# A fused macaron block: the pair swap and the rotation of the next head's queries one unit later

### What does this kernel compute?

```
def _rope(x):                      # angles: position times frequency
    x1 = x[..., 0::2]; x2 = x[..., 1::2]
    rot = jnp.stack([x1 * cos - x2 * sin, x1 * sin + x2 * cos], axis=-1)
    return rot.reshape(x.shape)

def attn(x, Wq, Wk, Wv, Wo):       # 2048 positions, 16 heads of 128, 4 kv heads
    q, k, v = ...                  # x @ W.T, split into heads
    q = _rope(q); k = _rope(k)
    k = jnp.repeat(k, 4, axis=1); v = jnp.repeat(v, 4, axis=1)
    scores = jnp.einsum('bhqd,bhkd->bhqk', q, k) / sqrt(128)
    scores = jnp.where(causal, -inf, scores)
    out = jnp.einsum('bhqk,bhkd->bhqd', softmax(scores), v)
    return merge_heads(out) @ Wo.T

def ffn(x, w1, w2, w3):            # weights quantized to -1, 0, 1; width 5632
    return bitlinear(sigmoid(bitlinear(x, w1)) * bitlinear(x, w2), w3)

x = x + 0.5 * ffn(layernorm(x), w1, w2, w3)
x = x + attn(layernorm(x), Wq, Wk, Wv, Wo)
x = x + 0.5 * ffn(layernorm(x), w1, w2, w3)
```

### What does the change do?

Three conditions move by one unit: the place of Qp in the list of accumulator users, its matmul on TensorE, and the rotation (three operations) on VectorE. In unit 2 Qp now stands ahead of V and K; in unit 3 the rotation stands behind the eviction of that unit's scores. With the list, the neighbours of every user change: `Q AV Qp O V AV O` of a head becomes `Q AV O Qp V AV O`.

```diff
@@ build_program, acc_keys
                 if u == 0 and nx:
                     acc_keys.append(("Q",) + nx)
-                if u == 1 and nx:
+                if u == 2 and nx:
                     acc_keys.append(("Qp",) + nx)
@@ dve_attention
-                    if u == 2 and nx:
+                    if u == 3 and nx:
                         dve_rope_q(dve, nx[0], nx[1])
```

### What does the profiler show before the change?

The page is one execution under the profiler, slowest core; times in us unless marked ns, Lnnn a source line. Parts: engine busy times, 40 slices in busy tenths (PEclk is TensorE's granted clock), DMA queues, the critical chain, the costliest instruction groups (busy, mean ns, idle before and its releaser), DMA issues.

```text
span 5197.5 us, 70081 instructions; the slowest of 8 cores (5182.4 to 5197.5 us)
## 1 busy us (share of the span) xinstructions
PE 4749.8 (91%) x25814; PEld 2405.5 (46%) x25814; DVE 1620.7 (31%) x2817; ACT 1308.1 (25%) x1790; POOL 626.7 (12%) x898
## 2 busy tenths in 40 slices
PE   0599989999999999779899888799999999999999
PEld 0244434444444444436566555544444444444444
DVE  1455667541111000345667566111110000000000
ACT  5543331001111000355667678011110000000000
POOL 0000111110000000113344444100000000000000
PEclk9999999999999999989999999899999999999999
DMA  8999999754343234233524223411112321111132
GB/s 283 312 335 310 332 334 315 237 189 110 92 102 98 61 106 146 82 132 125 177 91 148 87 86 114 149 59 62 63 55 80 103 96 39 39 39 39 43 106 77
DMA packets 199053, 708.29 MB, mean 136 GB/s; under 512 B 26496, under 2 KB 42880, under 8 KB 154752
## 3 DMA queue, kind: packets, MB, share of 16 engines
q1 hardware_dynamic: 161856, 576.89, 34.5%
q0 software_dynamic: 36864, 126.91, 7.4%
HBM read 618.76 MB, written 126.88 MB: 143 GB/s over the span
## 4 chain that ended last, share of the span: by engine, by line
PE 80%; DMA 9%; issue 4%; DVE 4%; ACT 1%; SPq 0%; POOL 0%; DVEq 0%; ACTq 0%; POOLq 0%
PE PS L456 42%; PE PS L476 23%; PE PS L556 5%; PE PS L575 3%; DMA RING<-w1t 2%; PE PS L604 2%; DMA RING<-w2t 2%; DMA RING<-w3t 2%; PE PS L666 2%; PE PS L624 1%; DMA X2D<-TXO 1%; DVE stats L390 1%; DVE SB L966 1%; DMA LX<-X1D 1%; DMA RES<-w1t 1%
## 5 line engine op out<-in xcount | busy, mean ns | idle before, releaser
L456 PE MATMUL PS<-HT,W 128*128 128x512 bf16 x11264 | 2450.8, 380 | 41.0 <-DVE HID L839 29.8
L456 PEld LDWEIGHTS PS<-HT,W 128*128 128x128 fp8e4 x11264 | 1102.8, 98 | 1377.3 <-issue 66.1
L476 PE MATMUL PS<-W,HID 128*128 128x512 fp8e4 x5632 | 1216.2, 379 | 7.1 <-DVE HID L839 7.1
L476 PEld LDWEIGHTS PS<-W,HID 128*128 128x128 bf16 x5632 | 550.7, 98 | 672.5 <-issue 8.9
L839 DVE TENSOR_TENSOR HID<-HID,PS 128x1024 bf16<-128x1024 bf16 x176 | 214.6, 1219 | 1637.0 <-PE PS L456 1637.0
L692 ACT ACTIVATE HID<-PS 128x1024 bf16<-128x1024 f32 x176 | 180.2, 1024 | 1885.1 <-PE PS L456 1884.8
L1069 POOL TENSOR_SCALAR PB<-PB,rsum 128x1024 bf16<-128x1024 bf16 (+7 forms) x384 | 329.9, 865 | 759.6 <-DVE rsum L953 759.0
L849 DVE SCALAR_TENSOR_TENSOR XO<-PS,XI 128x512 f32<-128x512 f32 x128 | 88.5, 691 | 922.6 <-PE PS L476 922.6
L783 ACT ACTIVATE PT<-PS 128x1024 bf16<-128x1024 bf16 (+7 forms) x384 | 283.6, 773 | 169.9 <-PE PS L604 168.6
L796 ACT ACTIVATE PB<-SB,mxn 128x128 bf16<-128x128 f32 (+15 forms) x256 | 308.5, 1205 | 3.0 <-DVE rsum L953 2.0
L556 PE MATMUL PS<-HQ,WQR 128*128 128x512 bf16 x1280 | 302.0, 391 | 2.6 <-DMA WQR<-AWQ 1.5
(11 more groups left out here) (62 smaller groups left out, 1988.3 us busy)
## 6 DMA issues: line engine op xcount, KB each, us to landing
RING<-w2t SPq DMA_DIRECT2D x88, 1024.0 KB, 11.3
RING<-w3t SPq DMA_DIRECT2D x88, 1024.0 KB, 11.7
RING<-w1t SPq DMA_DIRECT2D x66, 1024.0 KB, 10.6
W<-Q1D SPq DMA_DIRECT2D x132, 256.0 KB, 2.8
W<-Q2D SPq DMA_DIRECT2D x132, 256.0 KB, 2.7
W<-Q3D SPq DMA_DIRECT2D x132, 256.0 KB, 2.8
OWR<-AWO SPq DMA_DIRECT2D x32, 1024.0 KB, 6.4
WQR<-AWQ SPq DMA_DIRECT2D x64, 512.0 KB, 3.6
```

What stands on the lines that cost most here:

```text
L456: ins = pe.matmul(bank(2 * pair + t), w8(w)[:, k * P:(k + 1) * P], HT4[:, 4 * t:4 * t + 4, k, :], start=(k == 0), stop=(k == DC - 1))
L476: ins = pe.matmul(bank(t), HID[:, k * HALF + t * P:k * HALF + (t + 1) * P], w8(w8_y(ph, dc, q))[:, f * 512:(f + 1) * 512], start=(k == 0), ...
```

### How fast was the old version?

| | us |
|---|---|
| median of 3 runs | 5705.26 |
| lowest and highest of them | 5193.66, 5891.62 |
| the profiled execution | 5199.02 |
| span of its slowest core | 5197.5 |
| TensorE busy in the span | 4749.8 |
| VectorE busy | 1620.7 |
| ScalarE busy | 1308.1 |
| GpSimd busy | 626.7 |

### What was predicted before the run?

TensorE was taken to set the pace in stages one to three, sharing it with VectorE's evictions in the fourth. Losses of 15 + 21 + 15 + 18, about 69 us on 5193.66 (profiled 5199.02), gave 5265 us, range 5210 to 5315.

### Did it help?

Change in run time: +2.5%.

The changed kernel is slower: the ratio of its time to that of the kernel before is 1.025, 95% interval 1.02 to 1.0301, with 5327.47 us as its lowest time against 5193.66. The forecast was 5265 us, the range 5210 to 5315, with a chance of 0.12 for a loss of over 2%.

The account below looks back on a forecast made before the run.

Parts of the forecast that it names:

- The stall of the output tile: Unit 3's output tile waits for the rotation's second multiply: about 2.8 us a head in stage two, 3.6 in stage three.
- The saving at the product of probabilities and values: Unit 2's values' product no longer waits for the rotation's bank: about 0.9 us a head back in stage two, 1.0 in three.
- The first and fourth stages: Next head's first scores wait for queries rotated a unit later: 0.5 us a head in stage one, 0.6 net in four.
- The heads with a key projection: Four heads each in stages two and three: a staged-keys wait partly hides the stall; 1.5 to 2.2 us each, 15 in all.
- 16 plain heads of the second and third stages: Eight plain heads in each stage lose net about 1.9 and 2.6 us a head: 15 and 21 us.
- all others: Stages one and four and the last heads: queries come late for the next head's first scores, together some 18 us.
- The way out that it named: Earlier reciprocal and scaling free later units, so the output tile's stall is made up within the head: about 5190 us.

### Why the prediction had the direction right and the size wrong

**The main cause.** The change put the rotation of the next head's queries on VectorE behind the eviction of unit 3's scores. TensorE waits for it in two places soon after: the second output tile of a head (in unit 3) takes the bank that the rotation's second multiply reads, and the next head's first scores need the rotated queries. With nothing but the rotation moved ahead of that eviction, in the same unit, the kernel took 5171.94 us, where the changed one took 5327.47 us (beside 5193.66 for the kernel before) and the one before 5188.97 (on the same chip as the 5171.94). So the late rotation is the whole loss: directly as waits of TensorE, about 80 us, and through the clock that fell with these waits, another 53 or more.

**The stall of the output tile: right.** The prediction added the end of unit 3's evictions and two multiplies of the rotation, and had 2.8 us in the second stage (its own figures give 2.9) and 3.6 in the third. The trace after shows 2.79 and 3.46 us. The saving at the product of probabilities and values was right as well: it no longer waits in the second stage, and 0.55 us instead of 1.63 in the third.

**The clock: not in the sum at all.** This is the step that failed. The prediction counted only what TensorE waits, and took the work behind a wait at its old length, without giving a reason. In the trace after, an output tile that took 1.91 us takes 3.31 us behind one of the waits of 2.79 us, and a query projection that took 3.61 us takes up to 6.44 behind one of 2.67. Over the whole execution, the query and key projections are busy 339.9 instead of 302.0 us and the output tiles 263.8 instead of 250.4, 51 us together with the same number of matmuls; with the waits filled they are at 295.4 and 252.5. The granted clock of stretches that were at 1.00 before is 0.83 in the first stage, 0.94 in the second and fourth and 0.98 in the third: part of each stretch ran at the lower of the clock's two levels, 1.2 instead of 2.4 GHz. Filling the waits with unused matmuls brought all four back to 1.00 and the span from 5330.0 to 5277.1 us, and nearly all plain heads of the second stage, 16.4 to 18.4 us without the filling, to 16.4. The Trainium skill, "TensorE: Matmul & The Clock Gate", Part 1, says that the throttled state is the default and that activity releases it. By that rule extra work in a wait can pay for itself, and the trace agrees: 53 us less with more matmuls.

**The first and fourth stages: half and all of what the waits cost, and far too little with the clock.** The prediction gave 0.5 and 0.6 us a head for the queries that come late. With the waits filled, heads take 10.8 us (9.8 before, so 1.0, twice the forecast) and 22.15 (21.5, so 0.6). Without the filling they take up to 13.6 and 23.8. The two stages grew by 25.6 and 22.8 us, where 18 was forecast for them and the last heads of the other two together.

**The heads with a key projection: the waits nearly right, the clock missing again.** The prediction gave 1.5 and 2.2 us a head, 15 us in all, because it took a wait for staged keys to hide part of the stall. By the starts of the rotation these eight heads grew by 11.7 us in the second stage (76.5 to 88.2) and 20.3 in the third (86.8 to 107.0), 32 us in all. With the waits filled they grew by 6.1 and 11.6, together 17.7, so the waits cost about what was forecast and the clock the other 14. The reason given for the third stage was wrong all the same: before, there was no wait ahead of the keys' pair swap in its heads, so nothing was there to overlap, and the product with the values got nothing back: its wait for the residual is 1.71 us in both traces. One such head of the changed kernel has the full 3.46 us ahead of the output tile, and then 3.35 us for a tile that took 1.91:

```profile
2858.13 3.35 PE L575 MATMUL PS<-OWR,AO 128*128 128x256 bf16 x16 [3.46 <-DVE SC L914]
...
2867.97 1.20 PE L666 MATMUL PS<-PT,VT 128*128 128x256 bf16 x10 [1.71 <-DVE TXO L937]
```

**The sum.** The forecast was 69 us. By the spans the waits by themselves cost about 80 (the kernel with the filled waits spans 5277.1 us, the one before 5197.5), and the clock about 53 more: 132.5 us between the two spans. By groups of heads (growth of the attention in us, from the starts of the rotation):

| | forecast | waits filled | changed kernel |
|---|---|---|---|
| 16 plain heads of the second and third stages | 36 | 39.7 | 49.9 |
| 8 heads with keys there | 15 | 17.7 | 31.9 |
| all others | 18 | 37.2 | 57.2 |

Of the 37.2, 12.5 are harm that the filling itself did in four heads of the first stage (79.8 us, beside 67.3 in the changed kernel), which leaves 25. So the forecast of the waits was near, a little low in every group, and the missing term of the clock took the time out of the range, with more than half of that term in the last group, the heads of the first and fourth stages above all.

**The way out that it named.** The prediction's strongest way to no loss was that earlier reciprocals and scaling would let the head make up the stall. The waits of the transposes for GpSimd's scaling did fall from 30.1 to 18.0 us, but the waits for the rotation rose from 0.6 to 68.8 us ahead of the output tiles and from 3.0 to 75.9 ahead of the scores.

**What the bank did.** With the pair swap put behind the value or key projection, so that the output tile no longer shares its bank with the rotation, the wait moved to the next head's scores: 1.83 us in the second stage, 2.52 in the third. Heads fell to 15.26 us in the second stage and stayed at 20.65 in the third, with a projection of 4.74 us behind the wait. TensorE waits for the rotation in two places, so moving one of them away is not enough. And the new order of the banks is no cost by itself: with the swap in its new place and the rotation back in unit 2, behind the residual that is added to the first output tile, the kernel took 5167.76 us, 21 us less than the one before on the same chip. With the rotation ahead of that residual it took 5219.39 us (on another chip, where the one before took 5192.23): the product with the values then waits for the residual, 1.88 us in the second stage and 2.54 in the third.

### What carries over to other kernels?

Where its inputs are ready, short work that another engine waits for goes ahead of the long eviction in a unit, even if it is the younger work: here the order of two pieces within one unit of VectorE was worth 155 us (5171.94 against 5327.47). When a list that hands out banks changes by one place, write down for each user whom it now waits for and where that release stands in the other engine's order. And when a change adds waits to TensorE, put a term for the matmuls behind them at the lower clock into the range too: here it was about 53 of 132.5 us.

### What did the runs show of the hardware?

In these runs neither the length of a wait nor its place in a head told by itself whether the clock fell. In the third stage of the changed kernel seven plain heads in a row wait the same 3.46 us ahead of the same output tile. Behind the first four waits the tile keeps its 1.91 us, behind the next two it takes 3.57 and 3.32, and behind the seventh 1.91 again:

```profile
2743.16 1.91 PE L575 MATMUL PS<-OWR,AO 128*128 128x256 bf16 x16 [3.46 <-DVE SC L914]
2763.52 3.57 PE L575 MATMUL PS<-OWR,AO 128*128 128x256 bf16 x16 [3.46 <-DVE SC L914]
```

With the pair swap behind the value or key projection, a wait of 2.52 us ahead of the next head's scores had a projection of 4.74 instead of 3.62 us behind it, and waits of 1.83 us in the second stage one of 3.61, head after head; in the fourth stage of the changed kernel a wait of 1.78 us was enough for one of 5.22. In the second stage of the changed kernel heads of 16.4 and of about 17.8 us took turns (16.41, 17.82, 16.41, 17.77), with the output tile at 1.91 or at about 3.3 us; with the wait filled, nearly all took 16.4. How the chip decides which wait lowers the clock stays open.
